# A gated recurrence and a routed feed-forward on one core: the second x requested at the start, copies moved from GpSimd to ScalarE, the first batch's VectorE order, a grouped warm-up and the last tile's end

## What was changed

In the first batch: the second x is requested right behind the first loads. xT for the router is copied from PSUM by ScalarE (`whole`) in place of GpSimd's sum of high and low part, in all batches. ScalarE negates two of the four routed weights. ScalarE rounds the first half of xT before the third recurrence weight and takes the forget gates ahead of the exponentials, and both squares ahead of the gated high parts; its first `unit_act` stands ahead of `shared_high`. The mean is subtracted as it is, without a negated copy. VectorE's statistics of the second x stand ahead of the recurrence, its first `basis` ahead of `mix`. GpSimd starts two weight loads between its two half `rstd`s and, in all batches, sums the squares ahead of the low parts. TensorE's warm-up has three groups, two of which wait for a mark of VectorE's and GpSimd's work, and six more transposes follow the first real ones; `coef_sums` goes ahead of the first unit. In the last batch the last tile's `mix_transpose` goes ahead of its shared projections, and `mixed_low` and `residual` of that tile ahead of `finish` of the tile before.

```diff
@@ -42,7 +42,8 @@
     LN_EPS, RMS_EPS, FFN_EPS = 1e-5, 1e-5, 1e-8
-    WARM_UP = 24
+    WARM_UP = (18, 6, 5)
+    BRIDGE = 6
     assert NB == 4 and NT == 4 and KC == 2 and DC == 2 and NE == P and T == 512
...
@@ -260,8 +261,9 @@
             sp.dma_start(sha_st[:], shared_w).then_inc(sha_loaded, 16)
+            sp.dma_start(x_sb[1][:], x_v[1]).then_inc(x_loaded[1], 16)
             for b in range(NB):
-                if b < LAST:
+                if 0 < b < LAST:
                     sp.wait_ge(gated_ready, b * DC + 1)
...
@@ -280,45 +282,42 @@
             def normalise(b):
-                pool.wait_ge(moments_ready, moments_at(b, 1))
+                pool.wait_ge(moments_ready, moments_at(b, 0))
                 nc.gpsimd.tensor_tensor(rstd[:], vareps[:], neghalf[:], ALU.pow).then_inc(rstd_ready, 1)
-                pool.wait_ge(moments_ready, moments_at(b, 2))
                 wait_apart(pool, rstd_ready, rstd_at(b, 1))
                 for j in range(NT):
-                    nc.gpsimd.tensor_scalar(xn[:, j], x_sb[b % 2][:, j], negmean[:, j:j + 1], rstd[:, j:j + 1],
-                                            ALU.add, ALU.mult).then_inc(xn_ready, 1)
-
-            def join(b, h):
-                pool.wait_ge(xlo_ready, b * 2 + h + 1)
-                s = tokens(h)
-                nc.gpsimd.tensor_tensor(xT[:, :, s], xT_hi[b % 2][:, :, s].bitcast(fp32),
-                                        xT_lo[b % 2][:, :, s].bitcast(fp32), ALU.add).then_inc(xT_ready, 1)
+                    nc.gpsimd.tensor_scalar(xn[:, j], x_sb[b % 2][:, j], mv[:, j, 0:1], rstd[:, j:j + 1],
+                                            ALU.subtract, ALU.mult).then_inc(xn_ready, 1)
 
             def low_part(lo, whole, hi, done):
                 nc.gpsimd.tensor_tensor(lo, whole, hi.bitcast(fp32), ALU.subtract).then_inc(done, 1)
 
-            for h in range(2):
-                pool.wait_ge(moments_ready, moments_at(0, h * 2 + 1))
+            def half_rstd(h):
+                pool.wait_ge(moments_ready, moments_at(0, h))
                 nc.gpsimd.tensor_tensor(rstd[:, h * HT:(h + 1) * HT], vareps[:, h * HT:(h + 1) * HT], neghalf[:, 0:HT],
                                         ALU.pow).then_inc(rstd_ready, 1)
+
             def rou_round(w):
                 nc.gpsimd.dma_start(rou_hi[:, w], routed_w[w]).then_inc(rouhi_loaded[w], 16)
 
             def rou_rest(w):
+                nc.gpsimd.dma_start(rou_lo[:, w], routed_w[w], accum_op=ALU.add).then_inc(roulo_loaded[w], 16)
+
+            half_rstd(0)
+            rou_round(0)
+            rou_round(1)
+            half_rstd(1)
+            rou_round(2)
+            rou_round(3)
+            nc.gpsimd.dma_start(down_hi[:], down_w).then_inc(downhi_loaded, 16)
+            for w in range(2):
+                pool.wait_ge(rouneg_ready, w + 1)
+                rou_rest(w)
+            for w in range(2, 2 * NU):
                 pool.wait_ge(rouhi_loaded[w], 16)
                 nc.gpsimd.tensor_scalar(rou_lo[:, w], rou_hi[:, w].bitcast(fp32), -1.0, 0.0, ALU.mult,
-                                        ALU.add).then_inc(rouneg_ready, 1)
-                pool.wait_ge(rouneg_ready, w + 1)
-                nc.gpsimd.dma_start(rou_lo[:, w], routed_w[w], accum_op=ALU.add).then_inc(roulo_loaded[w], 16)
-
-            rou_round(0)
-            rou_round(1)
-            join(0, 0)
-            rou_round(2)
-            rou_round(3)
-            join(0, 1)
-            nc.gpsimd.dma_start(down_hi[:], down_w).then_inc(downhi_loaded, 16)
-            for w in range(2 * NU):
+                                        ALU.add).then_inc(rouneg2_ready, 1)
+                pool.wait_ge(rouneg2_ready, w - 1)
                 rou_rest(w)
             pool.wait_ge(downhi_loaded, 16)
             nc.gpsimd.tensor_scalar(down_lo[:], down_hi[:].bitcast(fp32), -1.0, 0.0, ALU.mult,
@@ -326,11 +325,11 @@
             pool.wait_ge(downneg_ready, 1)
             nc.gpsimd.dma_start(down_lo[:], down_w, accum_op=ALU.add).then_inc(downlo_loaded, 16)
             for b in range(NB):
+                pool.wait_ge(state2_ready, b * DC + DC)
+                nc.gpsimd.tensor_tensor(sumsq, state2[:, 0], state2[:, 1], ALU.add).then_inc(sumsq_ready, 1)
                 for d in range(DC):
                     pool.wait_ge(gatedhi_ready, b * DC + d + 1)
                     low_part(gated_lo[:, d], gated[:, d], gated_hi[:, d], gatedlo_ready)
-                pool.wait_ge(state2_ready, b * DC + DC)
-                nc.gpsimd.tensor_tensor(sumsq, state2[:, 0], state2[:, 1], ALU.add).then_inc(sumsq_ready, 1)
                 for d in range(DC):
...
@@ -340,21 +339,28 @@
                     normalise(b + 1)
-                    join(b + 1, 0)
-                    join(b + 1, 1)
 
         @block.scalar
         def _(sc):
-            sc.dma_start(router_sb[:], router_w).then_inc(router_loaded, 16)
             sc.dma_start(amps_sb[:], amps.rearrange("e (k c) -> e k c", c=2)).then_inc(small_loaded[0], 16)
             sc.dma_start(escale_sb[:], escale).then_inc(small_loaded[1], 16)
             sc.dma_start(gnorm_sb[:], gnorm).then_inc(small_loaded[2], 16)
+            sc.dma_start(router_sb[:], router_w).then_inc(router_loaded, 16)
             nc.scalar.preload_act_table_set("exp_and_others")
 
             def high(b, h):
                 sc.wait_ge(xt_ready, b * 2 + h + 1)
                 nc.scalar.activation(xT_hi[b % 2][:, :, tokens(h)], xt_ps[b][h][:].rearrange("p (k t) -> p k t", k=KC),
                                      ACT.Copy).then_inc(xhi_ready, 1)
+
+            def whole(b, h):
+                sc.wait_ge(xlo_ready, b * 2 + h + 1)
+                nc.scalar.activation(xT[:, :, tokens(h)], xt_ps[b][h][:].rearrange("p (k t) -> p k t", k=KC),
+                                     ACT.Copy).then_inc(xT_ready, 1)
+
+            def rou_negate(w):
+                sc.wait_ge(rouhi_loaded[w], 16)
+                nc.scalar.activation(rou_lo[:, w], rou_hi[:, w].bitcast(fp32), ACT.Copy, scale=-1.0).then_inc(rouneg_ready, 1)
 
...
@@ -414,18 +420,23 @@
                 if b == 0:
-                    for w in range(3):
-                        rec_high(w)
+                    rec_high(0)
+                    rec_high(1)
                     high(0, 0)
+                    rec_high(2)
+                    whole(0, 0)
                     high(0, 1)
                     sc.wait_ge(sha_loaded, 16)
                     nc.scalar.activation(sha_hi[:], sha_st[:], ACT.Copy).then_inc(shahi_ready, 1)
+                    whole(0, 1)
+                    rou_negate(0)
+                    rou_negate(1)
                     take_logits(0)
+                    for d in range(DC):
+                        forget(0, d)
                     for j in range(NT):
                         exps(0, j)
                     for d in range(DC):
-                        forget(0, d)
-                    for d in range(DC):
                         inputs(0, d)
                         outgate(0, d)
                     for d in range(DC):
@@ -447,9 +459,12 @@
                         shared_act(b, d)
+                if b == 0:
+                    unit_act(0, 0, 0)
                 for d in range(DC):
                     shared_high(b, d)
-                unit_act(b, 0, 0)
+                if b > 0:
+                    unit_act(b, 0, 0)
                 unit_act(b, 0, 1)
                 unit_act(b, 1, 0)
                 take_mixedT(b, 0)
@@ -460,6 +475,9 @@
                     high(b + 1, 0)
                     high(b + 1, 1)
                 unit_act(b, 2, 1)
+                if b < LAST:
+                    whole(b + 1, 0)
+                    whole(b + 1, 1)
                 unit_act(b, 3, 0)
...
@@ -471,33 +489,27 @@
         def _(dve):
-            def moments(b, js, bn_at, mv_at):
-                wait_apart(dve, bn_ready, bn_at)
+            def tile_stats(b, js):
+                for j in range(js.start, js.stop):
+                    nc.vector.bn_stats(bn[:, j], x_sb[b % 2][:, j]).then_inc(bn_ready, 1)
+
+            def moments(b, js):
+                wait_apart(dve, bn_ready, b * NT + js.stop)
                 for j in range(js.start, js.stop):
                     nc.vector.bn_aggr(mv[:, j], bn[:, j]).then_inc(mv_ready, 1)
-                dve.wait_ge(mv_ready, mv_at)
+                dve.wait_ge(mv_ready, b * NT + js.stop)
                 nc.vector.tensor_scalar(vareps[:, js], mv[:, js, 1], LN_EPS, None, ALU.add).then_inc(moments_ready, 1)
-                nc.vector.tensor_scalar(negmean[:, js], mv[:, js, 0], -1.0, None, ALU.mult).then_inc(moments_ready, 1)
 
             def stats(b):
                 dve.wait_ge(x_loaded[b], 16)
-                for j in range(NT):
-                    nc.vector.bn_stats(bn[:, j], x_sb[b % 2][:, j]).then_inc(bn_ready, 1)
-                moments(b, slice(0, NT), b * NT + NT, b * NT + NT)
-
-            def half_stats(h):
```

(62 more changed lines are left out.)

## What the kernel has to compute

```python
xn = _layernorm(x)                                   # x is 4 x 512 x 256
i, f, g = (einsum('bth,dh->btd', xn, W) for W in (Wi, Wf, Wg))
gate = sigmoid(f)
v = silu(i) * (1.0 - gate)
o = associative_scan of o[t] = gate[t] * o[t-1] + v[t]     # over the 512 tokens
o = o * rsqrt(mean(o * o, axis=-1) + 1e-5) * gnorm_w * g * sigmoid(g)
rec = einsum('btd,hd->bth', o, Wo)

probs = softmax(xn @ w_router)                       # 128 experts
topk_p, topk_idx = top_k(probs, 4)
topk_w = topk_p / (sum(topk_p) + 1e-8)
basis = silu(xn @ w_gate) * (xn @ w_up)              # 8 blocks of 128
p = amplitudes[..., 0] ** 2 + amplitudes[..., 1] ** 2
mix = p / (sum(p, axis=-1) + 1e-8)                   # 128 experts x 8 blocks
mixed = einsum('tek,tki->tei', mix[topk_idx], basis)
routed = einsum('teh,te->th', einsum('tei,ih->teh', mixed, w_down),
                topk_w * expert_scale[topk_idx])
shared = (silu(xn @ shared_w_gate) * (xn @ shared_w_up)) @ shared_w_down
out = x + rec + routed + shared
```

## Where the time went without the edit

| | before |
|---|---|
| median time (range) of 2 runs | 221.06 us (220.63 to 221.49) |
| the profiled execution: its time, its span | 220.76 us, 218.9 us |
| mean granted TensorE clock | 0.983 |
| busy: TensorE, VectorE, ScalarE, GpSimd | 206.6, 154.3, 82.6, 65.7 us |
| the chain that ended last: TensorE, VectorE, ScalarE, DMA | 67%, 13%, 7%, 5% |

### Its profile

The page is one execution under the profiler, slowest core; times in us unless marked ns, Lnnn a source line. Parts: engine busy times, 40 slices in busy tenths (PEclk is TensorE's granted clock), DMA queues, the critical chain, the costliest instruction groups (busy, mean ns, idle before and its releaser), DMA issues.

```text
span 218.9 us, 3126 instructions
## 1 busy us (share of the span) xinstructions
PE 206.6 (94%) x1116; PEld 175.4 (80%) x1116; DVE 154.3 (71%) x392; ACT 82.6 (38%) x164; POOL 65.7 (30%) x75
## 2 busy tenths in 40 slices
PE   7499995699999999999999999999999999999993
PEld 7399784588889778888889778888889778888883
DVE  2779895966978485766978485766978483566764
ACT  2423935023125864223125855223124855221120
POOL 1578827370400009170400009170400009220000
PEclk9979999799999999999999999999999999999999
DMA  6788996000000020000000020000000000000001
GB/s 179 242 277 215 191 203 160 0 3 24 0 25 27 24 96 1 0 4 24 0 27 24 24 96 1 3 0 24 0 27 24 24 0 3 0 1 24 4 24 48
DMA packets 7040, 11.36 MB, mean 52 GB/s; under 512 B 1008, under 2 KB 5232, under 8 KB 7024
## 3 DMA queue, kind: packets, MB, share of 16 engines
q0 software_dynamic: 1440, 5.51, 11.0%
q1 hardware_dynamic: 5008, 5.51, 7.2%
q10 hardware_dynamic: 576, 0.14, 0.6%
HBM read 9.05 MB, written 2.10 MB: 51 GB/s over the span
## 4 chain that ended last, share of the span: by engine, by line
PE 67%; DVE 13%; ACT 7%; DMA 5%; issue 5%; SPq 1%; DVEq 0%
PE gate_ps L783 20%; PE up_ps L783 19%; PE proj L712 9%; PE wide L705 8%; DVE si L531 3%; DMA rec_st<-rec_w 3%; DMA x_sb<-x 2%; PE wide L728 2%; DVE state L535 2%; PE up_ps L712 2%; ACT L379 2%; PE aux L798 1%; DVE decay L541 1%; PE wide L720 1%; PE aux L806 1%
## 5 line engine op out<-in xcount | busy, mean ns | idle before, releaser
L409 ACT ACTIVATE act<-gate_ps 128x512 f32<-128x512 f32 x32 | 19.0, 598 | 82.1 <-PE gate_ps L783 82.1
L585 DVE SCALAR_TENSOR_TENSOR mixed<-basis,coef,mixed 128x128 f32<-128x128 f32 x112 | 43.0, 384 | 4.0
L570 DVE TENSOR_TENSOR basis<-act,up_ps 128x512 f32<-128x512 f32 x32 | 22.0, 688 | 23.8 <-ACT act L409 23.8
L298 POOL TENSOR_TENSOR gated_lo<-decay,gated_hi 128x512 fp32r<-128x512 f32 x8 | 10.2, 1288 | 75.0 <-ACT gated_hi L395 75.0
L783 PE MATMUL gate_ps<-rou_hi,xT_hi 128*128 128x512 f32 x64 | 27.1, 423 | 2.1 <-DVE basis L570 2.1
L783 PE MATMUL gate_ps<-rou_hi,xT_lo 128*128 128x512 f32 x64 | 25.8, 402 | 0.0
L783 PE MATMUL up_ps<-rou_hi,xT_lo 128*128 128x512 f32 x64 | 25.6, 400 | 0.0
L783 PE MATMUL gate_ps<-rou_lo,xT_hi 128*128 128x512 f32 x64 | 25.6, 399 | 0.0
L783 PE MATMUL up_ps<-rou_hi,xT_hi 128*128 128x512 f32 x64 | 25.5, 399 | 0.0
L783 PE MATMUL up_ps<-rou_lo,xT_hi 128*128 128x512 f32 x64 | 25.5, 398 | 0.0
L294 POOL TENSOR_TENSOR xT<-xT_hi,xT_lo 128x512 f32<-128x512 f32 x8 | 10.5, 1337 | 24.0 <-DVE xT_lo L504 24.0
(11 more groups left out here) (185 smaller groups left out, 470.2 us busy)
## 6 DMA issues: line engine op xcount, KB each, us to landing
rou_hi<-routed_w POOLq DMA_DIRECT2D x4, 512.0 KB, 4.3
rou_lo<-routed_w POOLq DMA_DIRECT2D x4, 512.0 KB, 6.0
out<-out_sb SPq DMA_DIRECT2D x16, 128.0 KB, 1.7
x_sb<-x SPq DMA_DIRECT2D x3, 512.0 KB, 3.5
rec_st<-rec_w SPq DMA_DIRECT2D x3, 256.0 KB, 6.1
down_hi<-down_w POOLq DMA_DIRECT2D x1, 640.0 KB, 4.9
down_lo<-down_w POOLq DMA_DIRECT2D x1, 640.0 KB, 8.2
x_sb<-x SPq DMA_DIRECT2D x2, 256.0 KB, 3.8
```

What stands on the lines that cost most here:

```text
L298: nc.gpsimd.tensor_tensor(lo, whole, hi.bitcast(fp32), ALU.subtract).then_inc(done, 1)
L409: nc.scalar.activation(act[u][:], gate_ps[u][:], ACT.Silu).then_inc(act_ready[u], 1)
L570: nc.vector.tensor_tensor(basis[u][:], act[u][:], up_ps[u][:], ALU.mult).then_inc(basis_ready[u], 1)
L585: nc.vector.scalar_tensor_tensor(m[:], basis[u][:, k * P:(k + 1) * P], c, m[:], ALU.mult, ALU.add).then_inc(mix_steps, 1)
```

## On the chip

Change in run time: -2.1%.

| | before | after |
|---|---|---|
| median time | 220.76 us (217.78 to 222.83, 10 runs taken beside the changed kernel) | 215.51 us (214.24 to 216.22, 11 runs) |
| the profiled execution: its time, its span | 220.76 us, 218.9 us | 216.22 us, 214.4 us |
| busy: TensorE, VectorE, ScalarE, GpSimd | 206.6, 154.3, 82.6, 65.7 us | 205.5, 149.0, 88.9, 61.8 us |

The ratio of after to before is 0.979, with a 95% interval of 0.975 to 0.983: the kernel became 5.3 us faster. It is faster beyond the noise, but the interval holds 2%, so whether the gain is over 2% stays open.

A forecast was written before the change was run, and what follows sets the result against it. TensorE, busy for 94% of the span, was taken to set the time. First-batch waits (4.4 us), slow clock (1.7), front (1) and end (0.3) summed to 7.4 us: 213.7 us predicted, between 211.0 and 217.0.

The forecast's parts named there:

- two waits of TensorE in the first batch: Around TensorE's third unit: waits of 2.25 us for GpSimd's sum of squares and 2.11 us for VectorE's first product go, 4.4 us.
- the chain of waits: First batch: second x requested only after the first gated output, 5.39 us to arrive, then VectorE's statistics before the first basis product.
- where VectorE's later work is still wanted only at 36 us: First batch: statistics of the second x, about 2.4 us, fit ahead of the recurrence, as VectorE's later work is wanted at 36 us.
- The forecast's own counter-case: Early load delays weights, VectorE 2.4 us later makes TensorE wait at 36 us, slow clock behind; 3 us won, 218.0 us; within 2%: 0.11.
- The counter-case's other half: First batch: the early half megabyte of the second x delays the shared and routed weights; no size of its own.
- The clock term: TensorE after the first batch's waits: clock of 0.83 over ten microseconds goes with the waits, 1.7 us won.
- The front: Before the router: ScalarE's copies replace GpSimd's additions, ScalarE's first half starts earlier, grouped warm-up keeps the clock; 1 us of possible 2.
- The end and the copies: Last batch: earlier transpose and low part win perhaps 0.3 of a 0.69 us wait; ScalarE's two copies a batch fall into idle time.

## Review

### Why the prediction held in its range and missed a step

The kernel went from 220.76 to 215.51 us. The forecast was 213.7 us, between 211.0 and 217.0, so the time fell inside, but the gain was 5.3 us where 7.4 had been summed. Taken term by term:

- **Main cause of the gain: two waits of TensorE in the first batch went, as forecast.** Before, TensorE ended its second unit at 35.70 us and began the third at 41.08 us, 5.4 us later, with 2.25 us of waiting for GpSimd's sum of squares and 2.11 us for VectorE's first basis product. After, the second unit ended at 33.51 us and the third began at 34.15 us. That is 4.7 us, the biggest single term; 4.4 us had been forecast.
- **The early request of the second x was not needed for that.** The forecast saw the chain of waits run through the late load of x. The request does end the wait for the basis product: added alone to the kernel before, it did so in the traced execution, but 2.22 us of waiting for the sum of squares stayed, and a wait of 1.62 us appeared one unit later. The new order does it without the request: with x requested again only behind the first gated output and its statistics behind the first basis product, but all the rest of the change kept, the kernel took 214.65 us, no slower than the changed one, and neither wait came back. The first basis product stood ahead of the statistics there and the sum of squares ahead of the low parts, and since gating came earlier, the late request itself went out at 28.24 us instead of 32.00 us. So either one is enough for the basis product; which of the steps of the new order ended the wait for the sum of squares was not taken apart.
- **The step that failed: "where VectorE's later work is still wanted only at 36 us", and with it that no wait and no slow clock would be left.** The statistics were put ahead of the recurrence as if nothing behind them would be late. With them there, VectorE's first weighted sum began at 33.46 us, right among GpSimd's four low parts (32.25 to 37.33 us), and took 4.4 us instead of 1.4. The mean of squares, due by 37.2 us, came at 40.1 us; TensorE waited 2.98 us, and its clock stood at 0.83 over 40 to 50 us as before. With those low parts left out of the first batch the sum took 1.4 us, the wait was gone, and the kernel took 211.36 us, 4.2 us less. With all work kept and two of the four low parts moved behind the mean of squares, the three steps of the sum that were now free took 1.13 us instead of 2.97 and the wait fell to 1.1 us (214.45 us in all, since the delay then reached the next x). So the contention is shown, not only argued. The forecast's own counter-case had TensorE waiting here with the slow clock behind it, for a VectorE queue 2.4 us longer; the wait came, but not for that reason, as the same queue without the low parts was just in time (36.63 us, wanted at 36.67 us). The counter-case's other half, weights delayed by the early load, showed in no wait of TensorE's.
- The Trainium skill, page "SBUF — State Buffer", section "Who interferes with whom", says that VectorE and GpSimd share a port pair as an exclusive lock: a VectorE instruction with two inputs in SBUF contends with a GpSimd instruction that reads SBUF, one in a mode that uses both ports contends with GpSimd, and one with at most one SBUF input outside those modes does not. The trace agrees by instruction: with low parts running, the steps with two SBUF inputs took 1.29 and 1.27 us instead of 0.35, while the basis product, whose second input is in PSUM, took 0.68 us and the four statistics 1.40 us, as long as elsewhere. The scaling ahead of the sum, with one SBUF tensor as input, took 1.40 us instead of 0.29; that would fit a mode with both ports, but no row shows an instruction's mode.
- **The statistics' new place took back at least what the early request gave.** With x requested early and the statistics put back behind the first basis product, the kernel took 212.35 us, 3.2 us less than the changed one, of which about 1 us is the clock that did not fall. The rest is the shorter wait of 1.27 us, as GpSimd's low parts then run under the statistics, which they do not slow. With the request late as well, it took 214.65 us; its two runs that kept their clock took 213.57 and 213.89 us. So the early request is worth 1.2 to 1.5 us in that order, and 2.3 us with the falls of the clock.
- **The clock term missed.** 1.7 us were to come back between 40 and 50 us. In the traced execution they did not: the clock fell behind the wait of 2.98 us. Among the runs of the changed kernel, three kept a mean clock of 1.000 and took 214.24 to 214.67 us; the other eight, at 0.991 or 0.992, took 215.43 to 216.22 us. By the means of the two groups the fall is worth 1.2 us, and it does not come in every execution; where it fell in the runs without a trace is not shown.
- **The front was sized too low.** ScalarE's copies and earlier rounding and the new warm-up were put at 1 us of a possible 2. The recurrence's second half began at 16.50 us instead of 18.21 us, 1.7 us earlier, and TensorE's second unit ended 2.2 us earlier; the granted clock was 1.00 over the first 20 us, where the kernel before had 0.92 and 0.91. With the old warm-up put back the traced execution kept the clock and that gain too (15.82 us), so the rest of the change accounts for it there; over all its runs that kernel took 216.22 us (214.10 to 217.13), and what the warm-up is worth stays open. Which of ScalarE's steps gave how much was not taken apart.
- **The end and the copies were right.** The wait of 0.69 us for the last low part is gone, and the last batch from its third unit on takes 27.7 us instead of 28.2: 0.4 us, forecast 0.3. ScalarE's two more copies a batch cost nothing: a later batch takes 49.2 to 49.3 us instead of 49.4.

By the starts of the third unit, the sum is 6.9 us won up to there in the first batch, 3.2 us given back behind it, and 0.8 us in the later batches and at the end: 4.5 us between the two traced spans. Of the 3.2 us, 2.98 are the new wait; the slow clock stands in that stretch before and after. Against the forecast, 4.7 us were missed (the new wait of 3.0 and the clock's 1.7) and some 2 us came on top (1.2 at the front, 0.3 at the two waits, 0.5 later). That the second met over two fifths of the first was luck: without it the time would have been near 217.5 us by this sum (an estimate), just outside the range.

### What to carry to other kernels

When work is moved ahead on VectorE, look at what GpSimd will be doing at the time where the rest then lands: here a weighted sum read from SBUF lasted three times as long beside GpSimd's subtractions (4.4 us instead of 1.4), while batch statistics and products that read PSUM lasted as long as ever, so in this kernel the latter are what to place there. Before an early load gets the credit for a wait, ask whether the other reorderings remove the same wait on their own; here they did, in part by bringing the late request itself forward by 3.8 us. And a wait that goes shows the next one: sum the path to the following point where TensorE needs VectorE, not only to the wait that is removed.

### What the runs showed of the hardware

The clock after a wait was not settled by the length of the wait. In the traced execution of the changed kernel the 128x512 matmuls lasted 0.63 us instead of 0.39 from 41.45 us on, behind a wait of 2.98 us; in that of the same kernel with the old warm-up the granted clock stayed at 1.00 over 40 to 50 us, behind a wait of 2.99 us. A short GpSimd stream can also hold one VectorE instruction after another: with four low parts of some 1.27 us, one close behind the other, three steps of VectorE in a row each lasted until a low part ended (34.86, 36.19 and 37.49 us beside 34.78, 36.03 and 37.33 us).
